# Two narrow one-hot tiles of each unit on ScalarE instead of one, in the count of edges

## The chip, the cores and the metric

The kernel runs on one core of a Trainium2 chip. Time is the device time of one launch in microseconds (us). Three runs of the kernel before gave 3517.13, 3519.73 and 3531.07 us, a median of 3519.73 us.

## The reference, cut to what matters

The program is a graph network of 1250 nodes, 768 features and 41250 edges with 34 relations. Two blocks follow each other: two attention layers over the edges, then a relational layer and a plain graph layer, each block with a residual and a layer norm:

```python
edge_index = jnp.stack([src, dst])                       # 41250 edges
x = _layernorm(x + _L0_gnn_ref(x, edge_index, ...))      # two attention layers, softmax over the edges of a node
x = _layernorm(x + _L1_gnn_ref(x, edge_index, edge_type_34, ...))
# in _L1_gnn_ref:
agg = jax.ops.segment_sum(x[src], edge_type * n + dst, num_segments=N_REL * n)
cnt = jax.ops.segment_sum(ones,   edge_type * n + dst, num_segments=N_REL * n)
mean = agg / maximum(cnt, 1.0)
```

The attention needs no list of edges if it knows how often each pair (dst, src) occurs: a matrix of 1250 x 1250 counts. The relational layer needs the number of edges of each (dst, relation), 1250 x 34. Both are made by one stage, the counts of edges, and only this stage is touched by the change.

## The kernel before, in words

**The stage.** The edges were sorted beforehand into buckets of 128 destination nodes and padded, so that they stand in 360 tiles of 128 edges (an edge on each partition). Four tiles are a unit (`UT`), and there are 90 units (`UNITS`). For a tile, a narrow one-hot `oh_d` (128 edges x 128 destinations) and a wide one `oh_s` (128 edges x 1284, that is 1250 sources and 34 relations) are made, and TensorE adds their product to 1284 columns of PSUM, which lie in three banks (`CBANKS`: 512, 512 and 260 columns). The banks are never cleared: they hold running sums, and after each unit ScalarE copies the three banks to the place of the unit's bucket in SBUF; differences are taken behind the stage. All engines run the units in a loop over pairs, since the one-hots have two sets of buffers (`CB`).

**The order of a unit on each engine.**
- VectorE (L1557 to L1571): waits until TensorE is done with the unit two before (L1560); makes the 34 relation columns of four tiles at once (L1561); then for each tile t the narrow one-hot (L1569, for t = 0, 1, 2 only) and the wide one (L1570).
- TensorE (L2101 to L2114): bank by bank, four matmuls each. Bank j of a unit starts when ScalarE has copied bank j of the unit before (`cnt_copied`, L2105). In the first bank, tile t waits for VectorE (`cnt_oh`, L2108), the last tile also for ScalarE (`cnt_act`, L2110).
- ScalarE (L1000 to L1003): reads from SBUF into a register which bucket the unit has (L980, a load that its sequencer carries out), copies the three banks, each after TensorE's `cnt_psum` (L982, L983), and then makes the narrow one-hot of the last tile of the unit two ahead (`last_onehot`): v = |dst - i| (L991, Abs), then relu(1 - v) (L994), which waits for the Abs by `cnt_abs` (L993). The first two units' one-hots are made ahead of the loop (L998).

Each engine works in the order of its program. A helper instruction of an engine's sequencer (register arithmetic, a branch, the load of L980) stands in the trace under that engine's name with a q.

**Around it.** The stage starts when the sorted edges are there (`sorted_ready`, about 213 us) and ends with the last copy (about 454 us). What follows, the differences of the counts on VectorE and the first matmuls of the attention, needs all of it.

Of the kernel before, what the change touches and what calls it, by code (L numbers as in the profile page):

```python
# [6 lines left out]
ACT = mybir.ActivationFunctionType  # L7
AX = mybir.AxisListType
F32, F32R, F16, BF16, I32 = (mybir.dt.float32, mybir.dt.float32r, mybir.dt.float16,
                             mybir.dt.bfloat16, mybir.dt.int32)  # L10
ABSMAX = bass.bass_isa.ReduceOp.absmax

P = 128
# [6 lines left out]
def program(nc, x, src, dst, etype, norm_g, norm_b, W1, a_src1, a_dst1, b1, W2, a_src2, a_dst2, b2,  # L20
# [20 lines left out]
    UT = 4  # L41
# [11 lines left out]
    with ctx:  # L53
        def sb(name, shape, dt):
            return ctx.enter_context(nc.sbuf_tensor(name, shape, dt))

        def sem(name):
            return ctx.enter_context(nc.semaphore(name))
# [13 lines left out]
        def view(at, shape, dt=F32, parts=P):  # L72
            n = 1
            for s in shape:
                n *= s
            size = n * (2 if dt in (F16, BF16) else 4)
            assert at % 4 == 0 and size % 4 == 0 and at + size <= V0 + VSIZE, (at, size)
            v = arena[0:parts, at // 4:(at + size) // 4]
            if dt != F32:
                v = v.bitcast(dt)  # L80
            if len(shape) == 2:
                v = v.rearrange("p (a b) -> p a b", a=shape[0])
            elif len(shape) == 3:
                v = v.rearrange("p (a b c) -> p a b c", a=shape[0], b=shape[1])
            return v
# [3 lines left out]
        ones = sb("ones", [P, P], F32)  # L89
        tri = sb("tri", [P, P], F32)  # L90
        iota = sb("iota", [P, N], F16)
# [3 lines left out]
        dst_s = sb("dst_s", [P, ET], F32)  # L95
# [100 lines left out]
        CB = 2  # L196
        oh_s = view(V0, [CB * UT, CW], F16)
        XU = B0 + NT * N * 4 - 2 * D * 4
        oh_d = view(XU, [CB * UT, P], F16)
        last_d = [view(XU + CB * UT * P * 2 + i * P * 2, [P], F16) for i in range(CB)]  # L200
        assert UNITS % CB == 0
        prod = [view(V0 + 12288 + i * D * 4, [D]) for i in range(2)]
        W2s = view(V0, [KT, D2 + 2 * H2])
# [112 lines left out]
        cnt_oh, cnt_act, cnt_abs = sem("cnt_oh"), sem("cnt_act"), sem("cnt_abs")  # L316
# [609 lines left out]
        def _(act):  # L926
# [5 lines left out]
            for g, (a, b) in enumerate(X_GROUPS):  # L932
# [3 lines left out]
                for n in range(a, b):  # L936
                    r = rows(n)
                    nc.scalar.activation(xs[0:r, n, :], xs[0:r, n, :], ACT.Identity, bias=shift[0:r, n:n + 1],
                                         scale=rstd[0:r, n:n + 1]).then_inc(xn_ready, 1)

            act.wait_ge(col_loaded, 32)
            for g in range(len(NBANKS)):
                a, b = NBANKS[g]
                for k in range(KT):
                    act.wait_ge(xnT_psum, g * KT + k + 1)
                    nc.scalar.activation(xnT[:, k, a:b], bank[(g * KT + k) % 6][:, 0:b - a], ACT.Identity,
                                         bias=bcol[:, k:k + 1], scale=gcol[:, k:k + 1]).then_inc(xnT_ready, 1)
# [15 lines left out]
            for m in range(SORT_PARTS):  # L963
                with act.Fori(m * SORT_STEPS, (m + 1) * SORT_STEPS) as i:
                    for k in range(NL):
# [4 lines left out]
                                             scale=two_f[:, at]).then_inc(oh_two, 1)  # L970
# [14 lines left out]

            def last_onehot(u, s):

                v = last_d[s % CB]
                if s >= CB:
                    act.wait_ge(cnt_psum, u * len(CBANKS) + len(CBANKS))  # L990
                nc.scalar.activation(v, iota[:, 0:P], ACT.Abs, bias=dst_s[:, bass.ds(u * UT + (UT - 1), 1)],  # L991
                                     scale=-1.0).then_inc(cnt_abs, 1)
                act.wait_ge(cnt_abs, u + 1)  # L993
                nc.scalar.activation(oh_d[:, s % CB * UT + UT - 1, :], v, ACT.Relu, bias=ones[:, 0:1],  # L994
                                     scale=-1.0).then_inc(cnt_act, 1)

            act.wait_ge(sorted_ready, 1)
            for c in range(CB):  # L998
                last_onehot(c, c)
            with act.Fori(0, UNITS // CB - 1) as i:  # L1000
                for c in range(CB):
                    count_copy(i, c)
                    last_onehot(i * CB + (c + CB), c + CB)  # L1003
# [105 lines left out]
            for g, (a, b) in enumerate(NBANKS):  # L1109
                for k in range(KT):  # L1110
                    i = g * KT + k
                    act.wait_ge(o1T_psum, i + 1)
                    nc.scalar.activation(o1T[:, k, a:b], bank[O1_BANKS[k]][:, 0:b - a], ACT.Identity,
                                         bias=gcol[:, k:k + 1]).then_inc(o1T_ready, 1)
# [9 lines left out]
            for j in range(H2):  # L1124
                for g, (a, b) in enumerate(NBANKS):
                    i = j * len(NBANKS) + g
                    act.wait_ge(o2T_psum, i + 1)
                    nc.scalar.activation(o2T[0:C2, j, a:b], bank[O2_BANK + i][0:C2, 0:b - a], ACT.Identity,
                                         bias=b2col[0:C2, j:j + 1]).then_inc(o2T_ready, 1)
# [157 lines left out]
            for m, n in enumerate(X_ORDER):  # L1287
# [21 lines left out]
                if m >= 4:  # L1309
                    t = m // 2 - 2  # L1310
# [104 lines left out]
        def _(dve):  # L1415
# [141 lines left out]
            with dve.Fori(0, UNITS // CB) as i:  # L1557
                for j in range(CB):
                    u = i * CB + j
                    dve.wait_ge(cnt_psum, u * len(CBANKS) + len(CBANKS))  # L1560
                    nc.vector.tensor_tensor(oh_s[:, j * UT:(j + 1) * UT, N:CW],  # L1561
                                            iota[:, 0:R].unsqueeze(1).broadcast_to([P, UT, R]),
                                            typ_s[:, bass.ds(u * UT, UT)].unsqueeze(2).broadcast_to([P, UT, R]),
                                            ALU.is_equal)
                    for t in range(UT):
                        at = bass.ds(u * UT + t, 1)
                        s = j * UT + t
                        if t < UT - 1:
                            nc.vector.tensor_scalar(oh_d[:, s, :], iota[:, 0:P], dst_s[:, at], None, ALU.is_equal)  # L1569
                        nc.vector.tensor_scalar(oh_s[:, s, 0:N], iota[:, 0:N], src_s[:, at], None,  # L1570
                                                ALU.is_equal).then_inc(cnt_oh, 1)  # L1571
# [318 lines left out]
            for m, n in enumerate(X_ORDER):  # L1890
# [17 lines left out]
                if m >= 5:  # L1908
                    t = (m - 1) // 2 - 2
# [132 lines left out]
        def _(pe):  # L2042
            pe.wait_ge(const_ready, 9)

            for g, (a, b) in enumerate(NBANKS):
                pe.wait_ge(xn_ready, cdiv(b, P))
                for k in range(KT):
                    i = g * KT + k
# [52 lines left out]
            with pe.Fori(0, UNITS // CB) as i:  # L2101
                for jj in range(CB):
                    u = i * CB + jj
                    for j, (lo, hi) in enumerate(CBANKS):
                        pe.wait_ge(cnt_copied, u * len(CBANKS) + j + 1)  # L2105
                        for t in range(UT):
                            if j == 0:
                                pe.wait_ge(cnt_oh, u * UT + t + 1)  # L2108
                                if t == UT - 1:
                                    pe.wait_ge(cnt_act, u + 1)  # L2110
                            ins = nc.tensor.matmul(bank[j][:, 0:hi - lo], oh_d[:, jj * UT + t, :],  # L2111
                                                   oh_s[:, jj * UT + t, lo:hi],
                                                   start=False, stop=False, skip_group_check=True)
                        ins.then_inc(cnt_psum, 1)  # L2114
# [123 lines left out]
            for g, (a, b) in enumerate(NBANKS):  # L2238
                for k in range(KT):
                    i = g * KT + k  # L2240
# [24 lines left out]
            for j in range(H2):  # L2265
                for g, (a, b) in enumerate(NBANKS):
                    i = j * len(NBANKS) + g
# [351 lines left out]
```

## Time and profile before

The profiled execution took 3522.89 us; its span from the first to the last instruction is 3521.2 us, so 1.7 us lie around it.

| what | number |
|---|---|
| median of three runs | 3519.73 us |
| profiled execution, its span | 3522.89 us, 3521.2 us |
| TensorE busy, share of the span | 3207.0 us, 91% |
| VectorE busy | 2239.8 us, 64% |
| ScalarE busy | 1445.4 us, 41% |
| first and last narrow Abs of ScalarE (L991) | start at 213.6 and 449.1 us |
| first and last wide one-hot of VectorE (L1570) | start at 216.7 and 450.7 us |

Busy shares are averages over stages with different limits, so the stage is read by itself: what each engine does between 213 and 454 us, at what distance its instructions start, and who released them. Times within a stage are microseconds from the start of the span. A bracket behind a row is the time that the engine stood idle before it and the releaser that the trace infers for it; where a waiting instruction has several conditions, that inference can name one that was met long before.

### The profile page before, as it was taken

The page shows a single profiled execution, that of the slowest core. Times are in us where ns is not written, and L with a number is a line of the kernel's source. Part 1 is how long each engine was busy: PE and PEld are TensorE (multiplying, and loading weights), DVE is VectorE, ACT ScalarE, POOL GpSimd, SP SyncE. Part 2 cuts the span into 40 slices and gives each one's busy share as a digit, 9 for nine tenths or more (in the row PEclk, how much of TensorE's full clock was granted, in tenths as well). Part 3 has the DMA queues.
Part 4 walks back from the last instruction along what each step waited for, and adds up shares of the span by engine and source line. Part 5 has one row for each costly group of instructions (what it writes and reads, how often), then busy time and mean ns, then how long its engine had stood idle before and what let it go on. Part 6 is the DMA issues. An engine that isn't in the chain of part 4 may idle for free.

```text
span 3521.2 us, 59389 instructions
## 1 busy us (share of the span) xinstructions
PE 3207.0 (91%) x17127; PEld 1995.4 (57%) x17127; DVE 2239.8 (64%) x4612; ACT 1445.4 (41%) x2673; POOL 1642.7 (47%) x1373
## 2 busy tenths in 40 slices
PE   6989988988999999999999999999999988678888
PEld 4544458976555555555556666666666644334545
DVE  8989998869644444454446877778777744322224
ACT  3767737645433323333334545455454521000000
POOL 3720000003466565655424665655566446666661
PEclk9999999998999999999999999999999999889999
DMA  3020011021533333332334555556555554664441
GB/s 90 2 72 0 0 56 76 2 85 65 152 111 115 113 108 114 106 123 93 119 132 161 185 174 166 192 156 201 160 175 176 152 152 129 185 190 128 135 114 52
DMA packets 231357, 415.40 MB, mean 118 GB/s; under 512 B 38068, under 2 KB 180787, under 8 KB 231270
## 3 DMA queue, kind: packets, MB, share of 16 engines
q1 hardware_dynamic: 170400, 271.76, 22.6%
q0 software_dynamic: 60480, 142.01, 15.3%
q8 instruction: 52, 0.85, 0.1%
q10 hardware_dynamic: 390, 0.50, 0.0%
q14 instruction: 35, 0.29, 0.0%
HBM read 262.73 MB, written 151.32 MB: 118 GB/s over the span
## 4 chain that ended last, share of the span: by engine, by line
PE 67%; DVE 12%; issue 7%; POOL 4%; another core or an unknown queue 3%; ACT 2%; DMA 2%; DVEq 1%; SPq 0%; ACTq 0%; POOLq 0%
PE bank L2326 16%; PE bank L2323 16%; PE bank L2325 15%; PE bank L2312 6%; DVE arena L1570 3%; POOL placed_dram L760 3%; PE bank L2552 3%; PE bank L2299 2%; PE bank L2300 2%; PE bank L2225 2%; DVE arena L1632 2%; PE bank L2165 2%; PE bank L2563 2%; DVE arena L1670 1%
## 5 line engine op out<-in xcount | busy, mean ns | idle before, releaser
L2323 PE MATMUL bank<-arena 128*128 128x384 f16 x3675 | 1206.1, 328 | 59.3 <-ACT arena L1204 41.1
L2325 PE MATMUL bank<-arena 128*128 128x384 f16 x3675 | 1204.7, 328 | 2.6 <-issue 2.4
L2326 PE MATMUL bank<-arena 128*128 128x384 f16 x3675 | 1204.2, 328 | 3.0 <-issue 3.0
L1204 ACT ACTIVATE arena<-bank,winv 128x384 f32<-128x384 f32 x700 | 397.4, 579 | 988.2 <-PE bank L2326 806.7
L1812 DVE SCALAR_TENSOR_TENSOR arena<-bank,winv,arena 128x384 f32<-128x384 f32 x525 | 314.2, 613 | 410.8 <-PE bank L2326 390.3
L2323 PEld LDWEIGHTS bank<-arena 128*128 128x128 f16 x3675 | 361.3, 98 | 320.7 <-ACT arena L1204 49.9
L2326 PEld LDWEIGHTS bank<-arena 128*128 128x128 f16 x3675 | 361.3, 98 | 246.2 <-issue 11.3
L2325 PEld LDWEIGHTS bank<-arena 128*128 128x128 f16 x3675 | 361.6, 98 | 239.1 <-issue 16.0
L1737 DVE SCALAR_TENSOR_TENSOR arena<-arena,wscale 128x1152 f16<-128x1152 f32 x245 | 365.7, 1527 | 195.1 <-ACT arena L1137 179.0
L822 POOL DMA_INDIRECT arena<-y_half,idx_now x360 | 398.8, 1108 | 186.5 <-issue 103.2
L809 POOL DMA_INDIRECT w_now<-rel_inv_dram,idx_now x360 | 345.9, 961 | 245.4 <-ACT idx_now L1189 144.5
L836 POOL DMA_INDIRECT arena<-y_half,idx_now x360 | 343.9, 955 | 193.1 <-issue 109.8
L2312 PE MATMUL bank<-arena 128*128 128x384 f32 x720 | 277.3, 533 | 90.9 <-issue 49.8
L1799 DVE TENSOR_TENSOR arena<-arena,bank 128x384 f32 x180 | 99.4, 552 | 323.3 <-remote 143.6
L1137 ACT ACTIVATE arena<-arena,wscale 128x1152 f16<-128x1152 f32 x245 | 295.0, 1246 | 7.6 <-POOL arena L788 6.4
L845 POOL MEMSET arena<- 1x1250 f32 x1 | 1.1, 1136 | 609.5 <-DVE arena L1655 609.5
L2312 PEld LDWEIGHTS bank<-arena 128*128 128x128 f32 x720 | 143.7, 206 | 213.9 <-issue 109.0
L1179 ACT ACTIVATE agg_hi<-arena,typ_s 128x384 fp32r<-128x384 f32 x360 | 192.5, 607 | 170.2 <-PE bank L2300 146.1
L1778 DVE SCALAR_TENSOR_TENSOR agg_lo<-arena,typ_s,agg_hi 128x384 fp32r<-128x384 f32 x360 | 234.7, 652 | 16.3 <-ACT agg_hi L1179 13.3
L2111 PE MATMUL bank<-arena 128*128 128x512 f16 (+1 forms) x1080 | 213.2, 347 | 25.3 <-DVE arena L1570 18.7
L788 POOL TENSOR_TENSOR arena<-arena 128x1152 f32<-128x1152 f32 x35 | 92.3, 2637 | 286.5 <-DVE arena L1737 285.1
L2225 PE MATMUL bank<-arena 128*128 128x193 f32 (+6 forms) x1200 | 187.1, 319 | 20.1 <-DVE arena L1670 18.8
(247 smaller groups left out, 4213.0 us busy)
## 6 DMA issues: line engine op xcount, KB each, us to landing
y_half<-arena SPq DMA_DIRECT2D x306, 384.0 KB
arena<-in_L_gnn_W_rel_dram SPq DMA_DIRECT2D x68, 1152.0 KB
arena<-y_half,idx_now POOLq DMA_INDIRECT x720
y_half<-arena SPq DMA_DIRECT2D x34, 294.0 KB
w_now<-rel_inv_dram,idx_now POOLq DMA_INDIRECT x360
cT_dram<-arena SPq DMA_DIRECT2D x1, 5625.0 KB
arena<-cT_dram SPq DMA_DIRECT2D x9, 625.0 KB
arena<-in_x_dram SPq DMA_DIRECT2D x10, 384.0 KB, 8.9
```

Source lines behind the costliest of these rows:

```text
L809: nc.gpsimd.indirect_dma_start(out=w_now[:, c, t:t + 1], out_offset=None, in_=w_dram, in_offset=bass.IndirectOffsetOnAxis(ap=idx_now[:, c, ...
L822: nc.gpsimd.indirect_dma_start(out=graw[place * UT + t], out_offset=None, in_=y_dram[q], in_offset=bass.IndirectOffsetOnAxis(ap=idx_now[:, ...
L836: nc.gpsimd.indirect_dma_start(out=tail_rows[k], out_offset=None, in_=y_dram[HALVES - 1], in_offset=bass.IndirectOffsetOnAxis(ap=idx_now[: ...
L1137: nc.scalar.activation(by_rel(w_hi[m - 1]), block, ACT.Copy, scale=wscale[:, 0:1]).then_inc(w_hi_ready, 1)
L1204: nc.scalar.activation(y[half][:, :, c * CQ:(c + 1) * CQ], acc, ACT.Copy, scale=scale).then_inc(r_copied, 1)
L1737: nc.vector.scalar_tensor_tensor(by_rel(w_lo[m - 1]), block, wscale[:, 0:1], by_rel(w_hi[m - 1]), ALU.mult, ALU.subtract).then_inc(w_lo_re ...
L1812: nc.vector.scalar_tensor_tensor(to, acc, winv[:, 0:1], to, ALU.mult, ALU.add).then_inc(r_added, 1)
L2225: ins = nc.tensor.matmul(g.acc(b, r), ring[(h * NT + c) % 4][0:rc, b * P:b * P + r], g.h[0:rc, c, h, :], start=(c == 0 and b % g.per == 0) ...
L2312: nc.tensor.matmul(acc, tail_oh[place * UT + t], tail_rows[k], start=(t == 0), stop=(t == UT - 1))\
L2323: nc.tensor.matmul(acc, h, w_hi[m - 1][:, k, :], start=fresh and k == 0, stop=False, skip_group_check=True)
L2325: nc.tensor.matmul(acc, h, w_lo[m - 1][:, k, :], start=False, stop=False, skip_group_check=True)
L2326: ins = nc.tensor.matmul(acc, l, w_hi[m - 1][:, k, :], start=False, stop=k == KH - 1, skip_group_check=True)
```

## The change

ScalarE makes the narrow one-hots of the last two tiles of each unit (t = 2 and 3) instead of that of the last tile. It writes both absolute values, to two buffers, and then both relus, each of which waits for its own absolute value. VectorE makes the narrow one-hot only for t = 0 and 1. TensorE waits for ScalarE at t = 2 as well as at t = 3. `last_d` has four buffers instead of two.

```diff
-        last_d = [view(XU + CB * UT * P * 2 + i * P * 2, [P], F16) for i in range(CB)]
+        last_d = [view(XU + CB * UT * P * 2 + i * P * 2, [P], F16) for i in range(CB * 2)]
...
             def last_onehot(u, s):
-                v = last_d[s % CB]
                 if s >= CB:
                     act.wait_ge(cnt_psum, u * len(CBANKS) + len(CBANKS))
-                nc.scalar.activation(v, iota[:, 0:P], ACT.Abs, bias=dst_s[:, bass.ds(u * UT + (UT - 1), 1)],
-                                     scale=-1.0).then_inc(cnt_abs, 1)
-                act.wait_ge(cnt_abs, u + 1)
-                nc.scalar.activation(oh_d[:, s % CB * UT + UT - 1, :], v, ACT.Relu, bias=ones[:, 0:1],
-                                     scale=-1.0).then_inc(cnt_act, 1)
+                for k in range(2):
+                    nc.scalar.activation(last_d[s % CB * 2 + k], iota[:, 0:P], ACT.Abs,
+                                         bias=dst_s[:, bass.ds(u * UT + (UT - 2 + k), 1)],
+                                         scale=-1.0).then_inc(cnt_abs, 1)
+                for k in range(2):
+                    act.wait_ge(cnt_abs, u * 2 + (k + 1))
+                    nc.scalar.activation(oh_d[:, s % CB * UT + UT - 2 + k, :], last_d[s % CB * 2 + k], ACT.Relu,
+                                         bias=ones[:, 0:1], scale=-1.0).then_inc(cnt_act, 1)
...
-                        if t < UT - 1:
+                        if t < UT - 2:
                             nc.vector.tensor_scalar(oh_d[:, s, :], iota[:, 0:P], dst_s[:, at], None, ALU.is_equal)
...
-                                if t == UT - 1:
-                                    pe.wait_ge(cnt_act, u + 1)
+                                if t >= UT - 2:
+                                    pe.wait_ge(cnt_act, u * 2 + (t - UT + 3))
```

On ScalarE, in the loop, from the copy of the third bank to the load of the next unit's bucket (`arena` is the large SBUF buffer that holds the one-hots, `cnt_psum` is counted up by TensorE, `cnt_abs` by the absolute values). Before:

```order
L983 COPY arena<-bank 128x260
L990 ISA
L991 ISA [waits cnt_psum]
L991 ACTIVATE arena<-iota,dst_s 128x128
L993 REGISTER_ALU
L994 ACTIVATE arena<-arena,ones 128x128 [waits cnt_abs]
L980 ISA
L980 TENSOR_LOAD unit_bucket
```

And with the change:

```order
L983 COPY arena<-bank 128x260
L989 ISA
L991 ISA [waits cnt_psum]
L991 ACTIVATE arena<-iota,dst_s 128x128
L991 ISA
L991 ACTIVATE arena<-iota,dst_s 128x128
L995 ISA
L996 ACTIVATE arena<-arena,ones 128x128 [waits cnt_abs]
L995 REGISTER_ALU
L996 ACTIVATE arena<-arena,ones 128x128 [waits cnt_abs]
L980 ISA
L980 TENSOR_LOAD unit_bucket
```

Between the copies of one unit and the load for the next stand four activations instead of two, and the last of them waits for the second absolute value.

On VectorE, in the loop, from the narrow one-hot of tile 2 to the wait that opens the next unit. Before:

```order
L1569 ISA
L1569 TENSOR_SCALAR arena<-iota,dst_s 128x128
L1570 REGISTER_ALU
L1570 TENSOR_SCALAR arena<-iota,src_s 128x1250
L1570 ISA
L1570 TENSOR_SCALAR arena<-iota,src_s 128x1250
L1560 ISA
```

And with the change, from the wide one-hot of tile 1:

```order
L1572 REGISTER_ALU
L1572 TENSOR_SCALAR arena<-iota,src_s 128x1250
L1572 ISA
L1572 TENSOR_SCALAR arena<-iota,src_s 128x1250
L1572 ISA
L1572 TENSOR_SCALAR arena<-iota,src_s 128x1250
L1562 ISA
```

The narrow one-hot of tile 2 is gone, and three wide ones stand behind each other.

## Rows read from the trace of the kernel before

**Rows 1.** The page, busy time of each engine with its share of the span.

```profile
PE 3207.0 (91%) x17127; PEld 1995.4 (57%) x17127; DVE 2239.8 (64%) x4612; ACT 1445.4 (41%) x2673; POOL 1642.7 (47%) x1373
```

**Rows 2.** Busy time by stretch: length, engines, granted TensorE clock, DMA share, GB/s.

```profile
80.00:200.00 120.00, 113.22 (x579) 61.90 (x580) 119.95 (x457) 90.21 (x257) 93.64 (x74) 1.00 0.08 2
...
216.00:222.00 6.00, 3.39 (x7) 0.98 (x8) 5.68 (x15) 0.59 (x1) 3.24 (x6) 0.50 0.50 196
...
228.00:450.00 222.00, 201.27 (x1033) 100.38 (x1032) 220.41 (x687) 176.58 (x430) 0.00 (x0) 1.00 0.00 0
```

**Rows 3.** Groups of instructions, 228 to 450 us: busy, mean ns, idle before.

```profile
L983 ACT COPY arena<-bank 128x512 f32 x172 | 92.4, 589 | 42.7 <-PE bank L2111 26.5 <-issue 16.2
...
L991 ACT ACTIVATE arena<-iota,dst_s 128x128 f16<-128x128 f16 x86 | 36.4, 424 | 0.0
L994 ACT ACTIVATE arena<-arena,ones 128x128 f16<-128x128 f16 x86 | 34.6, 402 | 2.8
```

**Rows 4.** Timeline of ScalarE, two units: start, length, instructions, idle before.

```profile
321.44 1.35 ACT L983 COPY arena<-bank 128x512 f32 x3 [0.61 <-PE bank L2111]
322.67 0.42 ACT L991 ACTIVATE arena<-iota,dst_s 128x128 f16<-128x128 f16 x1
323.13 0.40 ACT L994 ACTIVATE arena<-arena,ones 128x128 f16<-128x128 f16 x1
323.91 1.35 ACT L983 COPY arena<-bank 128x512 f32 x3 [0.38 <-issue]
...
325.59 0.40 ACT L994 ACTIVATE arena<-arena,ones 128x128 f16<-128x128 f16 x1
326.62 1.35 ACT L983 COPY arena<-bank 128x512 f32 x3 [0.62 <-PE bank L2111]
```

**Rows 5.** Timeline of ScalarE at both ends of the steady stretch.

```profile
228.46 1.35 ACT L983 COPY arena<-bank 128x512 f32 x3 [0.64 <-PE bank L2111]
...
450.33 1.35 ACT L983 COPY arena<-bank 128x512 f32 x3 [0.38 <-issue]
```

**Rows 6.** Timeline of TensorE's weight loads, two units.

```profile
322.15 2.06 PEld L2111 LDWEIGHTS bank<-arena 128*128 128x128 f16 x12 [0.63 <-DVE arena L1570]
324.62 2.06 PEld L2111 LDWEIGHTS bank<-arena 128*128 128x128 f16 x12 [0.40 <-DVE arena L1570]
```

**Rows 7.** ScalarE's sequencer by line: ns min/median/max, first and last start.

```profile
L993 ACTq ALU_OP  x2: 35/35/35, 322.2 to 324.9; - x2
...
L980 ACTq FUSED_REGOPS  x2: 46/99/152, 323.1 to 323.5; - x2
L980 ACTq TENSOR_LOAD <-unit_bucket x1: 275/275/275, 323.2 to 323.2; - x1
...
L1000 ACTq FUSED_REGOPS  x1: 59/59/59, 325.8 to 325.8; - x1
```

**Rows 8.** Timeline of VectorE, the openings of three units and one tile.

```profile
319.49 0.30 DVE L1561 TENSOR_TENSOR arena<-iota,typ_s 128x136 f16<-128x136 f16 x1
...
322.01 0.29 DVE L1561 TENSOR_TENSOR arena<-iota,typ_s 128x136 f16<-128x136 f16 x1
322.22 0.25 DVE L1569 TENSOR_SCALAR arena<-iota,dst_s 128x128 f16<-128x128 f16 x1
322.38 0.54 DVE L1570 TENSOR_SCALAR arena<-iota,src_s 128x1250 f16<-128x1250 f16 x1
...
324.65 0.30 DVE L1561 TENSOR_TENSOR arena<-iota,typ_s 128x136 f16<-128x136 f16 x1
```

**Rows 9.** Timeline of ScalarE ahead of the loop, a relu and the next Abs.

```profile
214.00 0.40 ACT L994 ACTIVATE arena<-arena,ones 128x128 f16<-128x128 f16 x1
214.31 0.39 ACT L991 ACTIVATE arena<-iota,dst_s 128x128 f16<-128x128 f16 x1
```

**Rows 10.** Timeline of TensorE in the sort, and of its weight loads in unit 0.

```profile
102.37 1.22 PE L2087 MATMUL bank<-arena 125*128 125x360 f16 x6 [0.37 <-DVE arena L1531]
...
222.11 0.15 PEld L2111 LDWEIGHTS bank<-arena 128*128 128x128 f16 x1 [0.28 <-issue]
```

## The prediction

> **What bounds the kernel now.** The page's busy shares come first [rows 1], and they mislead here: TensorE 91% and VectorE 64% are means over the whole span, and the change touches only 213 to 454 us. So I read that stretch. By busy time [rows 2] VectorE is full there (220.41 of 222 us), TensorE has 201.27, ScalarE 176.58; one would say that VectorE bounds it and that ScalarE has 45 us to spare. The groups [rows 3] seem to agree: 42.7 us of idle time ahead of ScalarE's copies, 26.5 of it put down to TensorE.
>
> The distances between starts say otherwise. ScalarE's two units [rows 4]: from the copies to the Abs 1.23 us, Abs to relu 0.46, relu to the next copies 0.78; then 1.22, 0.46 and 1.03. Together 5.18 a pair, and the whole stretch [rows 5] gives (450.33 - 228.46) / 86 = 2.580 a unit, 5.16 a pair. The question is whether the 0.78 and 1.03, in which the engine stands idle for 0.38 and 0.62, are waits for others.
>
> They are not. The weights of a unit are loaded from 322.15 on [rows 6]; four of its twelve matmuls fill the first bank, so that bank is full well before 323.5, yet the copies of this unit start at 323.91 [rows 4]. Nor does the label "TensorE" on 0.61 and 0.62 hold: they belong to every second unit, the one behind the loop's branch. ScalarE's sequencer fills the gap [rows 7]: at 322.2 it has prepared the relu (L993), then does nothing until 323.1, when the relu starts; only then come the helper of L980, at 323.2 the load of the bucket (0.275), another helper at 323.5, and the copy at 323.91. Where the branch lies between, its last helper ends only at about 325.9, which is the 0.25 by which 1.03 exceeds 0.78. So ScalarE's sequencer stands at the relu until the Abs has written, and what follows takes a fixed 0.78 or 1.03 after that.
>
> The others follow it. TensorE starts a unit 0.12 behind the end of the first bank's copy: 321.44 + 0.59 = 322.03 against 322.15, 323.91 + 0.59 = 324.50 against 324.62 [rows 3, 4, 6]. The label names VectorE there, whose work also ended about then. VectorE is nearly tied: its units open at 319.49, 322.01 and 324.65 [rows 8], so 2.52 and 2.64; the 0.12 more is its wait for TensorE. ScalarE's chain is the bound, by some 0.1 us a pair, and VectorE is full behind it.
>
> **The change part by part.**
> *The absolute values and relus.* Let the first Abs start at 0. Now the relu starts at 0.46 and the sequencer goes on at once. With the change the second Abs starts behind the first; it takes 0.42 [rows 3], and its relu is let go 0.04 after its end (0.46 - 0.42). How far apart two Abs start, no row shows. From below, a relu and the next Abs, which does not wait, start 0.31 apart [rows 9]; from above, the 0.46 of an activation that waits for the one before. I take the overlap of rows 9, 0.40 - 0.31 = 0.09, off the 0.42 of an Abs in the loop: 0.33. The second relu is then let go at 0.33 + 0.42 + 0.04 = 0.79 instead of 0.46. By then the first relu is queued (the engine starts it at about 0.66, behind the second Abs) and the second is due at about 0.97; it ends by 1.37, ahead of the copies at 0.79 + 0.78 = 1.57. So each unit's chain grows by 0.33, whatever the order of the two relus: putting both Abs first does spare the second wait of 0.46, but not the second Abs.
>
> The Trainium skill (ScalarE: Activation LUTs, What ACT_TABLE_LOAD costs) has about 280 ns + 0.833 ns an element for an activation whose bias is a column, and an overlap of 93 ns for two in a row. An estimate by it is 387 ns for 128 elements, 294 ns from start to start, and 88 x 0.294 = 25.9 us for the sum below; rows 3 show 424 ns in the loop, and the overlap agrees with the 0.09 of rows 9.
>
> *How often.* 88 of the 90 calls stand in the loop, each between two units' copies: 88 x 0.33 = 29.0 us. The two calls ahead of the loop cost nothing: they start at 213.6 and need some 2 us, and the load for the first copy waits anyway for TensorE, whose first unit is not done before 221 us.
>
> *The load behind the relus.* It may have to wait until the second relu has left the queue. Today it runs 0.08 behind a relu that has just started, so no row tells. From below it costs nothing more; from above it starts at 0.97 instead of 0.79, and the chain grows by 0.97 - 0.46 = 0.51. I take nothing more, since the load today does not wait for the running relu to end (323.13 + 0.40 = 323.53 against 323.2).
>
> *VectorE.* One narrow one-hot less a unit, 0.16 from start to start [rows 8], 90 x 0.16 = 14.4 us. None of it is worth anything once ScalarE's chain needs 2.91 a unit: VectorE waits longer for TensorE. Only in the first two units, where VectorE leads, up to 0.3 us is won.
>
> *TensorE.* The added wait at t = 2 holds back the matmuls behind it, but is always met: in ScalarE's order both relus of a unit stand ahead of the copies of the unit before, and the unit's first matmul waits for one of these. TensorE's own work does not grow; its gap per unit (0.40 [rows 6]) becomes about 0.73 of 2.91.
>
> *Sum.* 29.0 - 0.3 = 28.7 us. The profiled execution took 3522.9, so it would take 3551.6; the median of the runs is 3.2 lower, so 3519.7 + 28.7 = 3548. What follows the stage starts when it ends, and moves as a whole.
>
> **The rivals.**
> *The engine's pace.* The load starts only when the second relu has begun: 88 x 0.51 = 44.9, less 0.3: 3564 us.
>
> *The sequencer doesn't stand at the relu* (the other side). Then the load would run beside the activations, and only the engine's pace would count: 1.22 + 0.33 + 0.33 + 0.31 + 0.31 = 2.50 a unit against 2.58 now. VectorE, at 2.52 less 0.16, would lie below, and the time would fall by 88 x 0.08 = 7 us, to 3513. It decides if the load's helper starts before the relu. Against it: nothing of L980 stands in rows 7 between 322.2 and 323.1. This is what a rule of the Trainium skill would give (Perfetto Trace Analysis, DVE / Act Engine Instruction): once an instruction is pushed into the wait queue, the sequencer is ready to decode the next, while the semaphore wait goes on in the queue. The trace disagrees for this wait, by the 0.9 us of rows 7.
>
> *ScalarE has slack.* If the label were right and 0.24 of the gap in every second unit a wait for TensorE, 44 x 0.24 = 10.6 us of the 28.7 would vanish: 3538. Against it stands the branch in the sequencer's rows.
>
> *TensorE's clock.* In 216 to 222 us the granted clock was 0.50 (1.2 GHz), and loads stood 0.43 apart [rows 2, 10]. At that level a unit would need 8 x 0.43 + 4 x 0.22 = 4.3 us (0.22 as 260 of 512 columns) and TensorE would be the bound: 88 x (4.3 - 2.58) = 151, so 3671. Against it: in the sort the engine stood idle for 0.37 of each 1.59 us, 23%, at a clock of 1.00 [rows 2, 10]; here it would be 0.73 of 2.91, 25%.
>
> **How the numbers follow.** Forecast 72% (its own range 3542 to 3554: the Abs 0.31 to 0.33 apart, and a few us between runs); engine's pace 14%; no standing at the relu 6%; slack 4%; clock 2%; the rest 2%. A change of under 0.5%, 17.6 us, is about what a measurement of this kernel can't tell from none; three runs of before lie 14 us apart. Over it lie the forecast, the pace, the clock and half of the slack: 0.90, of which I give 0.02 to the noise: slower 0.88. Within lie most of the second rival and what the slack and the noise leave: 0.09. Faster, 0.03, needs the second rival and more of VectorE's saving than it reckons. The range, 3537 to 3565, takes in the forecast, the pace and the slack.
>
> **What would show it.** On ScalarE: the second Abs 0.33 behind the first, the load's helper about 0.79 behind the first Abs, and pairs of 5.82 us instead of 5.16, all the same; in the stage 86 units in about 250 us. On VectorE: idle time ahead of L1563 in every unit, put down to TensorE; in TensorE, gaps of 0.7 us at an unchanged clock. Right only in part if the load starts later than the second relu's release. Wrong if pairs stay near 5.16 or below, with the load beside the activations, or if the stage grows by 29 us and the whole does not, which would mean that something behind it had been waiting for other things.

## The result, and the profile after

The changed kernel took 3547.29 us (median of ten runs, 3540.19 to 3549.88) against 3524.09 us (ten runs, 3517.13 to 3531.07) of the kernel before, measured beside it: a ratio of 1.0066 with a 95% interval of 1.0054 to 1.0077, so about 23 us slower (19 to 27). The profiled execution of it took 3547.58 us, with a span of 3545.8 us.

The stage first, by stretch (busy time with instruction counts in the order TensorE, its weight loads, VectorE, ScalarE, GpSimd, then granted clock, DMA share, GB/s), in the changed kernel:

```profile
228.00:450.00 222.00, 181.04 (x928) 89.94 (x929) 189.01 (x542) 194.43 (x542) 0.00 (x0) 1.00 0.00 0
```

In the same 222 us TensorE and VectorE do less than before [rows 2], 181 and 189 us instead of 201 and 220, and ScalarE does more, 194 instead of 177: fewer units fit, and TensorE's clock is still granted in full. The timeline of ScalarE, start, length, instructions and the idle time before them, answers to [rows 4]:

```profile
319.24 1.35 ACT L983 COPY arena<-bank 128x512 f32 x3 [0.48 <-PE bank L2113]
320.47 0.71 ACT L991 ACTIVATE arena<-iota,dst_s 128x128 f16<-128x128 f16 x2
321.06 0.70 ACT L996 ACTIVATE arena<-arena,ones 128x128 f16<-128x128 f16 x2
322.00 1.35 ACT L983 COPY arena<-bank 128x512 f32 x3 [0.24 <-PE bank L2113]
323.22 0.71 ACT L991 ACTIVATE arena<-iota,dst_s 128x128 f16<-128x128 f16 x2
323.82 0.69 ACT L996 ACTIVATE arena<-arena,ones 128x128 f16<-128x128 f16 x2
324.99 0.58 ACT L983 COPY arena<-bank 128x512 f32 x1 [0.48 <-PE bank L2113]
```

Two units take 2.76 and 2.99, 5.75 a pair instead of 5.16. Between copies and first Abs nothing changed (1.23 and 1.22). From the first Abs to the next copies it is 1.53 and 1.77, where it was 1.24 and 1.49. At the ends of the steady stretch, as in [rows 5]:

```profile
227.23 1.35 ACT L983 COPY arena<-bank 128x512 f32 x3 [0.75 <-PE bank L2113]
...
474.26 1.35 ACT L983 COPY arena<-bank 128x512 f32 x3 [0.23 <-PE bank L2113]
```

(474.26 - 227.23) / 86 = 2.872 us a unit against 2.580, so 0.293 more, 25.2 us over these 86 units. The span grew by 24.6 us. Behind the stage the rest of the program moved with it, to within 0.7 us: from the last of these copies to the end it is 3071.5 us (3545.8 - 474.26), where it was 3070.9 (3521.2 - 450.33).

Why the copies start when they do stands in the rows of ScalarE's sequencer (count, ns min/median/max, first and last start), beside those of the two Abs themselves:

```profile
L991 ACT ACTIVATE arena<-iota,dst_s x2: 408/416/425, 320.5 to 320.8; 128x128 f16<-128x128 f16 x2
...
L995 ACTq ALU_OP  x1: 35/35/35, 320.9 to 320.9; - x1
...
L980 ACTq FUSED_REGOPS  x2: 46/99/152, 321.2 to 321.6; - x2
L980 ACTq TENSOR_LOAD <-unit_bucket x1: 277/277/277, 321.3 to 321.3; - x1
```

The helper of the second relu (L995) starts at 320.9, when the first Abs has written; the load's first helper (L980) at 321.2, when the second has (320.77 + 0.41 = 321.18). Then the load, its second helper at 321.6, and the copies at 322.00: the same 0.78 behind the release of the last relu as before.

What the others do while ScalarE holds them, by groups in 228 to 474 us (busy, mean ns, idle before and its releasers):

```profile
L2113 PE MATMUL bank<-arena 128*128 128x512 f16 x688 | 163.2, 380 | 46.2 <-ACT arena L983 46.2
...
L1563 DVE TENSOR_TENSOR arena<-iota,typ_s 128x136 f16<-128x136 f16 x85 | 25.5, 300 | 36.4 <-PE bank L2113 36.4
```

The same group of TensorE before, in 228 to 450 us:

```profile
L2111 PE MATMUL bank<-arena 128*128 128x512 f16 x689 | 163.6, 380 | 20.7 <-DVE arena L1570 15.2 <-ACT arena L983 0.4
```

Of the 20.7 us that TensorE's matmuls waited before, the trace put 15.2 down to VectorE; now all 46.2 us are put down to ScalarE's copies (the rows of the weight loads still name VectorE in every second unit). VectorE waits for TensorE ahead of every unit, 36.4 us in all. The saving on VectorE has become waiting. TensorE's timeline shows a unit's twelve matmuls in 2.34 us without a gap, so the added wait at t = 2 holds none of them back:

```profile
322.71 2.34 PE L2113 MATMUL bank<-arena 128*128 128x512 f16 x12 [0.41 <-ACT arena L983]
```

### The profile page after: what moved, and what is told of

It is laid out like the page before. It is cut to its first block, busy times and chain, and to the rows that moved or that the text cites. A ratio compares the mean times of both kernels' runs of the same rounds, so it can differ in the third digit from the quotient of the medians.

```text
span 3545.8 us, 59655 instructions
## 1 busy us (share of the span) xinstructions
PE 3201.1 (90%) x17127; PEld 1990.9 (56%) x17127; DVE 2231.9 (63%) x4522; ACT 1485.2 (42%) x2853; POOL 1639.3 (46%) x1373
## 4 chain that ended last, share of the span: by engine, by line
PE 68%; issue 8%; DVE 7%; ACT 5%; POOL 4%; another core or an unknown queue 3%; DMA 2%; DVEq 2%; ACTq 1%; SPq 0%; POOLq 0%
PE bank L2328 16%; PE bank L2325 16%; PE bank L2327 15%; PE bank L2314 5%; POOL placed_dram L760 3%; PE bank L2113 3%; PE bank L2167 2%; PE bank L2554 2%; PE bank L2301 2%; PE bank L2302 2%; PE bank L2227 2%; DVE arena L1634 2%; PE bank L2565 2%; DVE arena L1672 1%
```

## The experiments

Each was run beside the kernel before on the same chip. Experiments 1 to 4 share one chip, where the kernel before took 3521.74 us; 5 to 7 share another, where it took 3545.16 us, so only differences and ratios carry over, not times.

**1. VectorE's part alone.** Is VectorE, busy for 99% of the stretch before, the bound? The kernel leaves out tile 2's own one-hot; its matmuls read tile 1's.

```diff
-                        if t < UT - 1:
+                        if t < UT - 2:
...
-                            ins = nc.tensor.matmul(bank[j][:, 0:hi - lo], oh_d[:, jj * UT + t, :],
+                            ins = nc.tensor.matmul(bank[j][:, 0:hi - lo], oh_d[:, jj * UT + (t if t != UT - 2 else UT - 3), :],
```

> The kernel before, with VectorE's part of the change alone: it no longer makes the narrow one-hot of tile 2 (that tile's matmuls use tile 1's instead, so the counts are left partly uncomputed). Theory, ScalarE's chain bounds the stage and VectorE only lies full behind it: pairs stay at 5.16 us and the whole within 2 us of before, 3522 to 3524 us. Rival, VectorE bounds the stage as its busy share says: 90 x 0.16 = 14 us less, 3510 us.

Measured: 3522.54 us, ratio 0.9999 (0.9990 to 1.0008). The timeline of ScalarE in this kernel, and how VectorE waits at the opening of its units:

```profile
317.66 1.35 ACT L983 COPY arena<-bank 128x512 f32 x3 [0.38 <-issue]
...
320.36 1.35 ACT L983 COPY arena<-bank 128x512 f32 x3 [0.61 <-PE bank L2111]
...
322.82 1.35 ACT L983 COPY arena<-bank 128x512 f32 x3 [0.38 <-issue]
```

```profile
318.40 0.30 DVE L1561 TENSOR_TENSOR arena<-iota,typ_s 128x136 f16<-128x136 f16 x1 [0.25 <-PE bank L2111]
...
320.87 0.30 DVE L1561 TENSOR_TENSOR arena<-iota,typ_s 128x136 f16<-128x136 f16 x1
...
323.56 0.30 DVE L1561 TENSOR_TENSOR arena<-iota,typ_s 128x136 f16<-128x136 f16 x1 [0.24 <-PE bank L2111]
```

The pair still takes 322.82 - 317.66 = 5.16 us, and VectorE now waits 0.25 at every second unit where it hardly waited before [rows 8]. So in the kernel before VectorE was full and yet not the bound: taking work off it alone is worth nothing.

**2. VectorE's part undone.** The reverse, in the changed kernel.

```diff
+        spare_d = [view(XU + CB * UT * P * 2 + (CB * 2 + i) * P * 2, [P], F16) for i in range(CB)]
...
                         if t < UT - 2:
                             nc.vector.tensor_scalar(oh_d[:, s, :], iota[:, 0:P], dst_s[:, at], None, ALU.is_equal)
+                        elif t == UT - 2:
+                            nc.vector.tensor_scalar(spare_d[j], iota[:, 0:P], dst_s[:, at], None, ALU.is_equal)
```

> The changed kernel, with VectorE's part undone: VectorE still makes the narrow one-hot of tile 2, into a spare buffer that nobody reads. Theory: ScalarE's chain of 2.88 us a unit leaves room for VectorE's 2.52, so the time is that of the changed kernel, 3547 us. Rival, VectorE's saving of 0.16 a unit is in the result and hides a larger loss: 14 us more, 3561 us.

Measured: 3547.98 us, ratio 1.0076 (1.0063 to 1.0089); the changed kernel had 1.0066 (1.0054 to 1.0077). By stretch:

```profile
228.00:474.00 246.00, 200.35 (x1026) 99.51 (x1027) 223.11 (x684) 215.67 (x601) 0.00 (x0) 1.00 0.00 0
```

VectorE is busy for 223 of the 246 us, ScalarE's work is that of the changed kernel, and the time too. VectorE's part of the change is worth nothing, in either direction. TensorE's added wait is in this kernel as well, but its timeline above shows no gap behind it; so the difference between the two kernels lies on ScalarE.

**3. The load early, one tile.** If the sequencer standing at the relu, with the load behind it, is what bounds the kernel before, then the load moved ahead of the relu must free it. The loop is turned by one step for this (`bucket(u)` is the load for unit u), so that the one-hots of unit k + 1, the load for unit k and the copies of unit k follow each other in one turn, with unit 0's load and copies ahead of the loop.

```diff
-            with act.Fori(0, UNITS // CB - 1) as i:
-                for c in range(CB):
-                    count_copy(i, c)
-                    last_onehot(i * CB + (c + CB), c + CB)
-            for c in range(CB):
-                count_copy(UNITS // CB - 1, c)
+            count_copy(bucket(0), 0)
+            with act.Fori(0, UNITS // CB - 1) as i:
+                for c in range(CB):
+                    b = last_onehot(i * CB + (c + CB), c + CB, i * CB + (c + 1))
+                    count_copy(b, i * CB + (c + 1))
+            count_copy(bucket(UNITS - 1), UNITS - 1)
...
                 nc.scalar.activation(v, iota[:, 0:P], ACT.Abs, bias=dst_s[:, bass.ds(u * UT + (UT - 1), 1)],
                                      scale=-1.0).then_inc(cnt_abs, 1)
+                b = None if unit is None else bucket(unit)
                 act.wait_ge(cnt_abs, u + 1)
```

> The kernel before, with the load of the next unit's bucket (and the loop's branch) moved ahead of the relu that the sequencer stands at; nothing else differs. Theory: ScalarE's chain falls to its engine's pace, 1.22 + 0.46 + 0.31 = 2.0 us a unit, and VectorE becomes the bound at 2.52: 88 x 0.06 = 5 us less than before, 3519 us. Rival, the gap ahead of the copies was a wait for TensorE: no difference, 3524 us.

Measured: 3517.77 us, ratio 0.9987 (0.9978 to 0.9996): 4 to 5 us less, where 5 were expected, and just clear of the noise. The stretch by engine, and the openings of VectorE's units:

```profile
228.00:440.00 212.00, 200.26 (x1013) 97.93 (x1011) 212.00 (x675) 176.39 (x422) 0.00 (x0) 1.00 0.00 0
```

```profile
317.72 0.33 DVE L1566 TENSOR_TENSOR arena<-iota,typ_s 128x136 f16<-128x136 f16 x1
...
320.24 0.33 DVE L1566 TENSOR_TENSOR arena<-iota,typ_s 128x136 f16<-128x136 f16 x1
...
322.76 0.33 DVE L1566 TENSOR_TENSOR arena<-iota,typ_s 128x136 f16<-128x136 f16 x1
```

VectorE is busy without a gap, 2.52 us a unit, and is the bound now, as expected. That also says how near the two were before: 2.52 against 2.58.

**4. The load early, two tiles.** The same turn of the loop in the changed kernel, with the load between the absolute values and the relus.

```diff
+                b = None if unit is None else bucket(unit)
                 for k in range(2):
                     act.wait_ge(cnt_abs, u * 2 + (k + 1))
```

> The changed kernel, with the load of the next unit's bucket (and the loop's branch) moved between the absolute values and the relus. Theory: ScalarE's chain falls from 2.88 to its engine's pace, 1.22 + 0.30 + 0.29 + 0.29 + 0.31 = 2.41 us a unit, VectorE needs 2.36: 88 x 0.17 = 15 us less than before, 3509 us. Rival 1, TensorE and its handshake with the copies bound it first, at about 2.5: 3517 us. Rival 2, the number of activations costs, not what the sequencer does behind them: 3547 us as the changed kernel.

Measured: 3514.04 us, ratio 0.9982 (0.9974 to 0.9991): by the ratio 6 us less than before, by the medians 7.7, where 15 were expected. That rival 2 is out is clear: with the load moved, four activations a unit are faster than two were. The time is close to that of rival 1 (7 us less), so whether TensorE is the bound has to be read from the trace. The timeline of ScalarE and its sequencer's load (L981):

```profile
317.77 1.34 ACT L986 COPY arena<-bank 128x512 f32 x3
319.00 0.70 ACT L994 ACTIVATE arena<-iota,dst_s 128x128 f16<-128x128 f16 x2
319.83 0.69 ACT L1000 ACTIVATE arena<-arena,ones 128x128 f16<-128x128 f16 x2
320.43 1.32 ACT L986 COPY arena<-bank 128x512 f32 x3
321.64 0.70 ACT L994 ACTIVATE arena<-iota,dst_s 128x128 f16<-128x128 f16 x2
322.23 0.69 ACT L1000 ACTIVATE arena<-arena,ones 128x128 f16<-128x128 f16 x2
322.82 1.06 ACT L986 COPY arena<-bank 128x512 f32 x2
```

```profile
L981 ACTq TENSOR_LOAD <-unit_bucket x2: 274/278/282, 319.2 to 321.4; - x2
L1008 ACTq FUSED_REGOPS  x1: 68/68/68, 318.8 to 318.8; - x1
```

From 320.43 to 322.82 a unit takes the engine's own pace, 2.39. From 317.77 to 320.43 it takes 2.66: the relus start 0.83 behind the first Abs instead of 0.59. There the branch (its last helper at 318.8) delays the load to 319.2, 0.2 behind the Abs, and the relus stand behind the load in the sequencer's order; in the other unit the load starts at 321.4, 0.3 ahead of the Abs. So the sequencer still bounds every second unit. Rival 1 is not what happens, though its time was near: one unit of two runs at 2.39, faster than its 2.5, the copies of both start right behind the relus, and the other unit loses its 0.27 ahead of the relus, where ScalarE waits for no other engine.

Whether the second tile on ScalarE adds anything to the early load is not settled: the ratios of experiments 3 and 4 overlap, and their units take 2.52 and 2.53.

**5. Absolute value and relu in turn.** What was the order, both Abs ahead of both relus, worth?

```diff
                 for k in range(2):
                     nc.scalar.activation(last_d[s % CB * 2 + k], iota[:, 0:P], ACT.Abs,
...
-                for k in range(2):
                     act.wait_ge(cnt_abs, u * 2 + (k + 1))
```

> The changed kernel with the order of the four activations changed: absolute value, its relu, absolute value, its relu. Theory: the sequencer stands at both relus in turn, 0.46 + 0.31 + 0.46 = 1.23 us behind the first Abs instead of 0.75, so a unit takes 2.87 + 0.48 = 3.35 us: 88 x 0.48 = 42 us more than the changed kernel, about 3589 us. Rival, only the engine's work counts, and the order does not matter: 3547 us.

Measured: 3606.27 us, ratio 1.0171 (1.0155 to 1.0186). The timeline of ScalarE:

```profile
319.27 1.35 ACT L983 COPY arena<-bank 128x512 f32 x3 [0.38 <-PE bank L2112]
320.50 0.42 ACT L991 ACTIVATE arena<-iota,dst_s 128x128 f16<-128x128 f16 x1
320.95 0.40 ACT L995 ACTIVATE arena<-arena,ones 128x128 f16<-128x128 f16 x1
321.26 0.39 ACT L991 ACTIVATE arena<-iota,dst_s 128x128 f16<-128x128 f16 x1
321.68 0.40 ACT L995 ACTIVATE arena<-arena,ones 128x128 f16<-128x128 f16 x1
...
325.89 1.35 ACT L983 COPY arena<-bank 128x512 f32 x3 [0.38 <-PE bank L2112]
```

The last relu starts 1.18 behind the first Abs (1.23 were expected). On this chip the kernel before took 3545.16 us, so this one costs 61 us more; the changed kernel costs 23 beside its own. The traces give the same 38 us: a pair takes 325.89 - 319.27 = 6.62 us where it took 5.75, which over 44 pairs is 38. So the order is a real saving within a change that loses.

**6. The load twice.** The disputed cost by itself, in the kernel before.

```diff
+                act.value_load(unit_bucket[0:1, bass.ds(i * CB + c, 1)], min_val=0, max_val=NT - 1)
                 b = act.value_load(unit_bucket[0:1, bass.ds(i * CB + c, 1)], min_val=0, max_val=NT - 1)
```

> The kernel before, with the load of the bucket made twice, one behind the other. Theory, the load is carried out behind the relu and ahead of the copies with nothing beside it that hides it: each costs some 0.54 us (load 0.28, helpers 0.17, the steps between them), 89 x 0.54 = 48 us more than before, 3570 us. Rival, the gap ahead of the copies is mostly a wait for TensorE and hides a second load in every second unit: 24 us more, 3546 us, or nothing.

Measured: 3593.25 us, ratio 1.0132 (1.0117 to 1.0148), 48 us more than the 3545.16 beside it.

```profile
318.22 2.34 PE L2112 MATMUL bank<-arena 128*128 128x512 f16 x12 [0.91 <-ACT arena L984]
...
319.19 0.40 ACT L995 ACTIVATE arena<-arena,ones 128x128 f16<-128x128 f16 x1
320.51 1.35 ACT L984 COPY arena<-bank 128x512 f32 x3 [0.92 <-PE bank L2112]
```

Relu to copies is 1.32 where it was 0.78 [rows 4], and the trace puts the 0.92 of idle time down to TensorE, though only the sequencer's work has grown. TensorE had long been done: it began this unit at 318.22, and its first four matmuls, 0.22 apart and 0.39 long, had filled the bank by about 319.3, 1.2 us ahead of the copies. That settles what such a label is worth here.

**7. The load early, a loop of four.** If one branch in two units costs 0.27 there, one in four should cost half as much.

```diff
-            with act.Fori(0, UNITS // CB - 1) as i:
-                for c in range(CB):
-                    b = last_onehot(i * CB + (c + CB), c + CB, i * CB + (c + 1))
-                    count_copy(b, i * CB + (c + 1))
+            with act.Fori(0, (UNITS - CB) // 4) as i:
+                for c in range(4):
+                    b = last_onehot(i * 4 + (c + CB), c + CB, i * 4 + (c + 1))
+                    count_copy(b, i * 4 + (c + 1))
```

> The changed kernel with the early load, and ScalarE's loop over four units instead of two. Theory: with the load early a unit takes 2.39 us where no branch lies in it and 2.67 where one does, since the load behind the branch comes too late for the first relu there; one branch in four units gives (3 x 2.40 + 2.67) / 4 = 2.47 a unit instead of 2.53, 5 us less than with the loop of two, 3509 us, and 13 us less than before. Rival, the 2.67 comes from TensorE or VectorE, whose loops stay pairs: 3514 us, as with the loop of two.

Measured: 3537.47 us against 3545.16 beside it, ratio 0.9975 (0.9965 to 0.9985). ScalarE's copies, with the activations and the load of the first unit:

```profile
320.36 1.34 ACT L986 COPY arena<-bank 128x512 f32 x3
321.57 0.72 ACT L994 ACTIVATE arena<-iota,dst_s 128x128 f16<-128x128 f16 x2
322.25 0.69 ACT L1000 ACTIVATE arena<-arena,ones 128x128 f16<-128x128 f16 x2
322.85 1.33 ACT L986 COPY arena<-bank 128x512 f32 x3
...
325.51 1.33 ACT L986 COPY arena<-bank 128x512 f32 x3
...
327.90 0.58 ACT L986 COPY arena<-bank 128x512 f32 x1
```

```profile
L981 ACTq TENSOR_LOAD <-unit_bucket x1: 284/284/284, 321.6 to 321.6; - x1
```

Here a unit took 2.49, then 2.66 (with the branch), then 2.39; the one ahead of them took 2.41 (from 317.95). Over the stage the mean is 2.49, where 2.47 was expected and the loop of two had 2.53. A branch in every fourth unit instead of every second one does shorten the stage, and only one unit in four shows the 2.66, while the loops of TensorE and VectorE stayed pairs: the rival is out. But a unit without a branch is 0.1 too long as well: its relus start 0.68 behind the first Abs instead of 0.59, and as in the unit with the branch a load that comes late (321.6) stands ahead of them. In total it is 7.7 us less than before by the medians, 9 by the ratio, where 13 were expected. The intervals of 4 and 7 overlap: that 7 is faster than 4 is seen in the lengths of their units, not in their times. Both are faster than the kernel before and than the changed one.

## Why the prediction was right, and where its sizes were off

- **The bound.** It was read from distances between starts, against the busy shares and against the labels. Experiments 1 and 3 bear it out from both sides: taking work from VectorE moves nothing, taking the load out of ScalarE's chain moves the bound to VectorE (in the time by 4 to 5 us, which alone would be little; in the trace plainly).
- **The cost of a unit** was put at 0.33 and is 0.293. Two pieces were over-sized: two Abs start 0.30 apart, not 0.33 (the second takes 0.41 instead of 0.42, and the overlap is 0.12 instead of 0.09), and the release of the second relu comes 0.75 behind the first Abs, not 0.79. The estimate by the Trainium skill (ScalarE: Activation LUTs, What ACT_TABLE_LOAD costs), 294 ns from start to start, was nearer to the 0.30 measured, but by two differences that offset each other: the first Abs took 425 ns against its 387, and the overlap was 0.12 us against its 0.093.
- **How often, and the start.** 88 times 0.293 is 25.8 us; the span grew by 24.6, the medians by 23.2, where 28.7 were forecast. The span's 24.6 is made up of 25.2 in the 86 units, less the 1.2 by which the first of them starts its copies earlier (227.23 against 228.46), plus 0.7 behind the last. The stage's very first copy starts 2.2 us earlier (219.01 against 221.17): VectorE's first unit starts 1.0 earlier (215.3 against 216.3), which the change does not reach, and takes 1.1 less, where 0.3 at most had been reckoned. How much of this the one-hot that is gone accounts for, no run shows.
- **The time itself** was forecast as 3548 us and measured as 3547.29. That this is so close is luck: the growth was put 5.5 us too high, and the kernel before, measured beside it, took 3524.09 us instead of 3519.73.
- **The load behind the relus.** The prediction left open whether it waits for the second relu to begin. It does not: it starts at 321.29 and the relu at 321.35. With it the rival of the engine's pace falls.
- **The sequencer stands at the relu.** The load starts only when the last relu is let go, also with two of them, and experiment 6 makes each load cost (3593.25 - 3545.16) / 89 = 0.54. By the Trainium skill (Perfetto Trace Analysis, DVE / Act Engine Instruction) the sequencer is ready to decode the next instruction once one has been pushed into the wait queue. The trace disagrees for this wait: in the kernel before the load's helper stood 0.9 us behind the relu's (322.2 and 323.1 [rows 7]).
- **VectorE's saving is worth nothing** was right for the steady stretch (experiments 1 and 2). **TensorE's clock** stayed at 1.00 in the stretch, though its gaps grew: in weight loads from 0.63 and 0.40 in turn [rows 6] to 0.93 and 0.69. The 0.73 reckoned for each went by the shorter of the two.

Not foreseen, in the experiments rather than in the prediction, was that the sequencer would stay the bound in every second unit once the load is early. The 0.25 of the branch had been seen [rows 7] and was then taken for hidden.

## What to carry to other kernels

An engine whose busy share is 80% can be the bound if its sequencer has work behind a wait: look for a distance between two starts that repeats to the hundredth, and read what the sequencer does in it. Work given to such an engine costs what it adds ahead of the last wait, even where the engine looks idle: here the second Abs cost 0.29 of its 0.41 us, while the second relu, which runs beside the load, cost nothing. And taking work off a full engine beside it gains nothing. Here moving one register load ahead of the wait was worth more than the division of labour: with it, the kernel that had lost 23 us gains 6 to 9, and the kernel with one tile gains 4 to 5.

## What the runs showed of the hardware

- ScalarE's sequencer did not run past an activation that waits for a semaphore (it stood for 0.9 us in the kernel before [rows 7]). It did run past one that is merely queued: in the changed kernel the load started (321.29) when the second relu had been let go but had not yet begun (321.35).
- A load of one word into a register cost 0.54 us of sequencer time with its helpers, of which the load itself is 0.28 (experiment 6); a taken branch cost about 0.25 (1.03 against 0.78 [rows 4], and 1.77 against 1.53 in the changed kernel).
- The releaser that a trace infers can be systematically wrong for a fixed gap: with the load made twice, the idle time ahead of the copies rose from 0.62 and 0.38, of which only the 0.62 had been put down to TensorE [rows 4], to 1.16 and 0.92, both put down to TensorE, and TensorE's work had not changed.
